# First pass in three single PSUM banks with a maximum for each, second pass in four

## The edit

The seven banks outside the context bank are dealt out anew: three single banks for the first pass and four for the second. Every maximum unit has a bank of its own, its own count in `m_done` and `reduced`, and its own reduction of up to 512 columns, where one reduction used to cover a pair. TensorE now waits for a free maximum bank ahead of each unit, not once a beat. The second pass is counted through all groups in a ring of four. The order of beats and value products stays. The diff, cut where only arguments change:

```diff
@@ -94,12 +94,12 @@
 EU = exp_units()
 NMU, NEU = len(MU), len(EU)
 NMP, NSP = NMU // PAIR, NEU // PAIR
-MBANKS, BANKS = 2, 3
+MBANKS, BANKS = 3, 4
 ERING = NEU // 2
 HEAD = 6
 TURN_UNIT = 28
 SLOTS = NEU + 1
-assert NMU % (PAIR * MBANKS) == 0 and RING3 * SLOTS % BANKS == 0
+assert MBANKS + BANKS == 7
 
 
 def slot_of(u):
@@ -291,9 +291,9 @@
         ps_qk = [[ps[:, w + (4 if n >= NT - MIXED else 0), :] for w in range(4)] for n in range(NT)]
         ps_xt = ps[:, 4:6, :]
         ps_v = ps[:, 6:8, :].rearrange("p b (h n) -> p (b h) n", n=D)
-        ps_m = [ps[:, 2 * a:2 * a + 2, :] for a in range(MBANKS)]
-        ps_s = [ps[:, 4 + a, :] for a in range(BANKS)]
-        ps_last = ps_s + [ps[:, a, :] for a in range(2 * MBANKS)]
+        ps_m = [ps[:, a, :] for a in range(MBANKS)]
+        ps_s = [ps[:, MBANKS + a, :] for a in range(BANKS)]
+        ps_last = [ps_s[((NG - 1) * SLOTS + a) % BANKS] for a in range(BANKS)] + ps_m
         ps_cx = ps[:, 7, :]
         ps_gu = [ps[:, 2 * a:2 * a + 2, :] for a in range(2)]
         ps_y = [ps[:, 4 + b, 0:D] for b in range(BLK)]
-        def score_bank(r, slot):
-
-            return ps_s[(r * SLOTS + slot) % BANKS]
-
-        def unit_bank(r, g, u):
...
-
-
-            return ps_last[u % len(ps_last)] if g == NG - 1 else score_bank(r, slot_of(u))
+        def max_bank(g, u):
+
+
+            return ps_m[(g * NMU + u) % MBANKS]
+
+        def score_bank(g, slot):
+
+            return ps_s[(g * SLOTS + slot) % BANKS]
+
+        def unit_bank(g, u):
+
+
+            return ps_last[u % len(ps_last)] if g == NG - 1 else score_bank(g, slot_of(u))
 
         def phase2_groups(body, first, last):
 
@@ -612,12 +617,12 @@
                 step = cols[-1] // P - cols[0] // P or 1
                 return blocks[:, cols[0] // P:cols[-1] // P + 1:step]
 
-            def max_matmul(r, i, p, o):
+            def max_matmul(r, g, i, p, o):
 
                 qb, k0, w, heads, diag = MU[PAIR * i + p]
                 assert heads[o] % PAIR == p
                 rows = slice(p * HALF, p * HALF + KROWS)
-                return nc.tensor.matmul(ps_m[i % MBANKS][:, p, o * w:(o + 1) * w],
+                return nc.tensor.matmul(max_bank(g, PAIR * i + p)[:, o * w:(o + 1) * w],
                                         qst[r][rows, heads[o] // PAIR, qb * P:(qb + 1) * P],
                                         kst[r][rows, heads[o] // PAIR, k0:k0 + w],
                                         start=(o == 0), stop=not diag, skip_group_check=True)
...
-            def free_score_bank(r, g, u):
+            def free_score_bank(g, u):
 
                 if g == NG - 1 and u >= BANKS:
                     if u < len(ps_last):
-                        pe.wait_ge(reduced, after(reduced, NMP * NG))
+                        pe.wait_ge(reduced, after(reduced, NMU * NG))
                     else:
                         pe.wait_ge(exp_done, after(exp_done, g * NEU + u - len(ps_last) + 1))
                     return
 
-                slot = slot_of(u)
-                if slot - BANKS == TURN_UNIT:
-                    pe.wait_ge(mx_split, g + 2)
-                before = (slot - BANKS) % SLOTS
-                passed = g * NEU if slot >= BANKS else (g - 1) * NEU
-                if before != TURN_UNIT:
-                    pe.wait_ge(exp_done, after(exp_done, passed + (before if before < TURN_UNIT else before - 1) + 1))
+                g_before, before = divmod(g * SLOTS + slot_of(u) - BANKS, SLOTS)
+                if before == TURN_UNIT:
+                    pe.wait_ge(mx_split, g_before + 2)
+                else:
+                    pe.wait_ge(exp_done, after(exp_done, g_before * NEU + (before if before < TURN_UNIT else before - 1) + 1))
 
             def beat(first, second):
 
@@ -656,7 +659,6 @@
                     t, r, g, i = first
                     if i == 0:
                         pe.wait_ge(stacks_landed[r], 2 * NP * PAIR * 16 * (t + 1))
-                    pe.wait_ge(reduced, after(reduced, g * NMP + i + 1 - MBANKS))
                     nm, masks = len(MU[PAIR * i][3]), MU[PAIR * i][4]
                 else:
                     nm, masks = 0, False
@@ -669,12 +671,14 @@
                 else:
                     ns, diags = 0, []
                 for k in range(PAIR):
+                    if first:
+                        pe.wait_ge(reduced, after(reduced, g * NMU + PAIR * i + k + 1 - MBANKS))
                     if second:
-                        free_score_bank(r2, g2, u + k)
+                        free_score_bank(g2, u + k)
                     for o in range(max(nm, ns)):
                         if o < nm:
-                            mm = max_matmul(r, i, k, o)
-                            if k and o == nm - 1 and not masks:
+                            mm = max_matmul(r, g, i, k, o)
+                            if o == nm - 1 and not masks:
                                 mm.then_inc(m_done, 1)
                         if o < ns:
                             mm = score_matmul(r2, g2, u + k, o)
@@ -684,13 +688,14 @@
                     cols = [(o + 1) * MU[PAIR * i][2] - P for o in range(nm)]
                     for half in range(2):
                         for p in range(PAIR):
-                            mm = masked(diagonal_blocks(ps_m[i % MBANKS][:, p], cols), mask_qk, p, half)
-                    mm.then_inc(m_done, 1)
+                            mm = masked(diagonal_blocks(max_bank(g, PAIR * i + p), cols), mask_qk, p, half)
+                            if half:
+                                mm.then_inc(m_done, 1)
                 if diags:
                     cols = [EU[u][o][4] for o in diags]
                     for half in range(2):
                         for k in range(PAIR):
-                            mm = masked(diagonal_blocks(unit_bank(r2, g2, u + k), cols), mask_kq, 1 - k, half)
+                            mm = masked(diagonal_blocks(unit_bank(g2, u + k), cols), mask_kq, 1 - k, half)
                             if half:
                                 mm.then_inc(s_done, 1)
 
...
@@ -991,16 +996,17 @@
 
             def pair_max(r, g, i):
 
-                dve.wait_ge(m_done, g * NMP + i + 1)
                 qb, k0, w, heads, _ = MU[PAIR * i]
                 h0, n = heads[0] // PAIR, len(heads)
-                dst = mx[r][:, :, h0:h0 + n, qb, k0 // 512]
-                nc.vector.tensor_reduce(dst, ps_m[i % MBANKS][:, :, 0:n * w].rearrange("p e (h k) -> p e h k", k=w),
-                                        AX.X, ALU.max).then_inc(reduced, 1)
+                for p in range(PAIR):
+                    dve.wait_ge(m_done, g * NMU + PAIR * i + p + 1)
+                    nc.vector.tensor_reduce(mx[r][:, p, h0:h0 + n, qb, k0 // 512],
+                                            max_bank(g, PAIR * i + p)[:, 0:n * w].rearrange("p (h k) -> p h k", k=w),
+                                            AX.X, ALU.max).then_inc(reduced, 1)
 
             def combine(r, g):
 
-                dve.wait_ge(reduced, after(reduced, (g + 1) * NMP))
+                dve.wait_ge(reduced, after(reduced, (g + 1) * NMU))
                 nc.vector.tensor_reduce(neg_mx[:], mx[r][:].rearrange("p e h i k -> p (e h i) k"), AX.X, ALU.max,
                                         negate=True).then_inc(mx_done, 1)
 
...
```

More of the change, by code:

```diff
@@ L630, in score_matmul @@
                 rows = slice(p * HALF, p * HALF + SROWS)
-                return nc.tensor.matmul(unit_bank(r, g, u)[:, col:col + w],
+                return nc.tensor.matmul(unit_bank(g, u)[:, col:col + w],
                                         kst[r][rows, h // PAIR, j * P:(j + 1) * P], qst[r][rows, h // PAIR, q0:q0 + w],
                                         start=(o == 0), stop=not diag, skip_group_check=True)
-            def free_score_bank(r, g, u):
+            def free_score_bank(g, u):
                 if g == NG - 1 and u >= BANKS:
                     if u < len(ps_last):
-                        pe.wait_ge(reduced, after(reduced, NMP * NG))
+                        pe.wait_ge(reduced, after(reduced, NMU * NG))
                     else:
@@ L727, in group, with free_score_bank_for_turn @@
                     elif kind == "turn" and ahead <= left:
-                        free_score_bank_for_turn(r, g)
-                        turn_max(g + 1, score_bank(r, TURN_UNIT))
-            def free_score_bank_for_turn(r, g):
+                        free_score_bank_for_turn(g)
+                        turn_max(g + 1, score_bank(g, TURN_UNIT))
+            def free_score_bank_for_turn(g):
                 pe.wait_ge(exp_done, after(exp_done, g * NEU + TURN_UNIT - BANKS + 1))
@@ L878, in exponentials @@
                         act.wait_ge(pv_done, after(pv_done, (g - 1) * NV + LAST_READ[(u + ERING) // HG] + 1))
-                    nc.scalar.activation(ering[:, u % ERING], unit_bank(r, g, u), ACT.Exp, scale=SCALE).then_inc(exp_done, 1)
```

(3 more changed lines are left out.)

## The program it belongs to

```python
xn = layernorm(x)                                  # x: (4, 1024, 256), float32
q, k, v = xn @ Wq, xn @ Wk, xn @ Wv                # 16 heads of 16
scores = einsum('bqhd,bkhd->bhqk', q, k)           # causal mask: -inf above the diagonal
attn = softmax(scores / 4)
attention = einsum('bhqk,bkhd->bqhd', attn, v).reshape(4, 1024, 256) @ Wo + bo
gate, up = xn @ lut[gate_idx].T, xn @ lut[up_idx].T    # 688 wide, table of 16 values
ffn = (silu(gate) * up) @ lut[down_idx].T
out = x + attention + ffn
```

## The kernel as it stood

| what | value |
|---|---|
| median of 3 runs | 791.21 us (789.78 to 792.88) |
| the profiled execution: its time, its span | 791.59 us, 789.8 us |
| TensorE matmul busy | 720.0 us, 91% |
| VectorE busy | 533.7 us, 68% |
| ScalarE busy | 440.4 us, 56% |
| GpSimd busy | 492.4 us, 62% |
| maxima (L998), VectorE | 320 instructions, 350.7 us |
| exponentials (L879), ScalarE | 576 instructions, 306.9 us |
| chain that ended last | PE 72%, ACT 8%, DVE 8%, DMA 7%, issue 3% |

### Its profile

One profiled execution on the slowest core, in us unless ns is written; L12 is line 12 of the kernel. 1 busy time (PEld: TensorE's weight loads), 2 busy tenths in 40 slices (PEclk: granted clock), 3 DMA queues, 4 the chain that ended last, 5 costly groups with the idle time before them and its releaser, 6 DMA issues.

```text
span 789.8 us, 16093 instructions
## 1 busy us (share of the span) xinstructions
PE 720.0 (91%) x6208; PEld 474.0 (60%) x6208; DVE 533.7 (68%) x657; ACT 440.4 (56%) x801; POOL 492.4 (62%) x187
## 2 busy tenths in 40 slices
PE   3998989898898898899899898888999999999998
PEld 2886655444444444444444444444468988998897
DVE  5677886777787777777777778778126654466353
ACT  3664426666677667667666667667942332324322
POOL 3530799999999999999999999000007441343220
PEclk9999987999999999999999999999999999999999
DMA  8899984526427516626625724700053334313400
GB/s 266 290 333 371 345 276 69 76 57 113 70 55 122 85 52 111 84 61 101 113 42 92 122 38 87 122 30 29 34 172 113 97 110 136 113 67 92 133 27 27
DMA packets 69824, 93.47 MB, mean 118 GB/s; under 512 B 24352, under 2 KB 47232, under 8 KB 69760
## 3 DMA queue, kind: packets, MB, share of 16 engines
q1 hardware_dynamic: 66048, 88.94, 46.1%
q10 hardware_dynamic: 3712, 3.67, 1.6%
HBM read 53.94 MB, written 38.01 MB: 116 GB/s over the span
## 4 chain that ended last, share of the span: by engine, by line
PE 72%; ACT 8%; DVE 8%; DMA 7%; issue 3%; SPq 1%; POOL 1%; DVEq 0%; ACTq 0%; POOLq 0%
PE ps L526 26%; PE ps L713 18%; PE ps L620 16%; ACT ering L879 8%; PE ps L606 5%; PE ps L631 5%; DVE mx L998 5%; DMA qk_parts<-parts 3%; DMA xin<-in_L_attn_x 2%; DMA context<-ctx_sb 1%; DMA per_sum<-one_over_sums 1%; SPq L408 1%; DVE xn L940 1%; DVE stat L926 1%; PE ps L699 0%
## 5 line engine op out<-in xcount | busy, mean ns | idle before, releaser
L998 DVE TENSOR_REDUCE mx<-ps 128x2 f32<-128x1024 f32 (+2 forms) x320 | 350.7, 1116 | 99.1 <-PE ps L606 54.3
L879 ACT ACTIVATE ering<-ps 128x512 f32<-128x512 f32 x576 | 306.9, 613 | 143.8 <-PE ps L606 111.1
L620 PE MATMUL ps<-kst,qst 48*128 48x512 f32 (+3 forms) x768 | 234.6, 408 | 47.9 <-ACT ering L879 30.5
L1158 POOL TENSOR_SCALAR lut_tmp<-idx,lut_b 128x1408 f32<-128x1408 int32 (+1 forms) x45 | 232.6, 5168 | 4.6
L620 PEld LDWEIGHTS ps<-kst,qst 48*128 48x128 f32 x768 | 113.1, 189 | 187.1 <-DVE mx L998 69.3
L631 PE MATMUL ps<-qst,kst 50*128 50x512 f32 (+3 forms) x768 | 222.0, 393 | 0.9 <-ACT ering L879 0.9
L713 PE MATMUL ps<-ering,vg 128*32 128x512 f32 (+3 forms) x1536 | 163.2, 513 | 1.0 <-ACT ctx_sb L885 0.5
L1160 POOL TENSOR_TENSOR wf<-wf,lut_tmp 128x1408 f32<-128x1408 f32 (+1 forms) x45 | 147.8, 3284 | 3.8
L631 PEld LDWEIGHTS ps<-qst,kst 50*128 50x128 f32 x768 | 112.7, 189 | 9.5 <-ACT ering L879 7.4
L897 ACT ACTIVATE gated<-ps 128x512 f32<-128x512 f32 (+1 forms) x48 | 28.6, 597 | 115.5 <-PE ps L526 115.5
L1054 DVE TENSOR_TENSOR hid<-ps,gated 128x512 f32<-128x512 f32 x40 | 27.7, 692 | 83.2 <-ACT gated L897 83.1
(11 more groups left out here) (88 smaller groups left out, 952.6 us busy)
## 6 DMA issues: line engine op xcount, KB each, us to landing
qk_parts<-parts SPq DMA_DIRECT2D x32, 512.0 KB, 8.3
qst<-qk_parts SPq DMA_DIRECT2D x96, 128.0 KB, 4.7
kst<-qk_parts SPq DMA_DIRECT2D x96, 128.0 KB, 7.1
context<-ctx_sb SPq DMA_DIRECT2D x16, 512.0 KB, 6.6
xn_turned<-xt SPq DMA_DIRECT2D x8, 512.0 KB, 8.4
v_rows<-v_sb SPq DMA_DIRECT2D x8, 512.0 KB, 7.1
vg<-v_rows SPq DMA_DIRECT2D x32, 128.0 KB, 6.2
xt<-xn_turned SPq DMA_DIRECT2D x8, 512.0 KB, 3.2
```

The costliest lines, as they stand in the source:

```text
L620: return nc.tensor.matmul(ps_m[i % MBANKS][:, p, o * w:(o + 1) * w], qst[r][rows, heads[o] // PAIR, qb * P:(qb + 1) * P], kst[r][rows, hea ...
L879: nc.scalar.activation(ering[:, u % ERING], unit_bank(r, g, u), ACT.Exp, scale=SCALE).then_inc(exp_done, 1)
L998: nc.vector.tensor_reduce(dst, ps_m[i % MBANKS][:, :, 0:n * w].rearrange("p e (h k) -> p e h k", k=w), AX.X, ALU.max).then_inc(reduced, 1)
L1158: then(nc.gpsimd.tensor_scalar(dst, idx[:, c0:c1], float(v), lut_b[:, v:v + 1], ALU.is_equal, ALU.mult))
```

## Measured

Slower: a run takes 1.3% more time than it did.

The changed kernel takes 802.9 us (median of 4 runs, 798.63 to 804.52), the kernel before 792.05 us (median of 4, 789.78 to 793.83). The ratio is 1.013, with a 95% interval of 1.008 to 1.0181: slower by 1.3%. The profiled execution took 801.73 us, with a span of 800.0 us.

A forecast was written before the change was run, and what follows sets the result against it. The prediction took TensorE's lockstep beats to be held by bank waits, handed from ScalarE's exponential to VectorE's reduction. A 12 us loss less about 6 us given back made net 6 us: 797 us, range 781 to 812.

The forecast's parts named there:

- slower as likeliest: Whole kernel: slower by over 0.5% had chance 0.50, within 0.5% 0.23, faster by over 0.5% 0.27.
- the stall is handed from ScalarE to VectorE: Attention stage, second half of a beat: the 1.40 us cycle on the exponential becomes 1.37 to 1.43 us on the reduction.
- the beat that the prediction took as its example: Attention stage: second score unit's matmul waited for the previous beat's first exponential; cycle 408.34 to 409.74, 1.40 us.
- the second reduction adds 0.16 us for every pair: VectorE's maxima: every pair pays the fixed part twice, 320 x 0.16 = 52 us more busy, about 88% in the stage.
- the beats whose scores have no mask: Some 4 beats in each of 14.7 groups, now held by 2 x 0.69 = 1.39 us, lose 0.2 us each: 12 us.
- beats with unmasked maxima and masked scores: In these beats VectorE may start on the first unit early, which gives back about 6 us.
- its net of 6 us: Whole kernel: 12 us lost at beats with unmasked scores, about 6 us given back, so 797 us.
- The case that the prediction made for a faster kernel: Attention stage: VectorE keeps up, about half of 30.5 us of waits go, 775 to 785 us; chance of faster 0.27.

## Afterwards

### Why the prediction came out as it did

The kernel became slower by 10.9 us (792.05 to 802.9 us), because the first pass was left with three single maximum banks in place of two double ones. (A beat is one step of TensorE; beats are numbered 0 to 19 by their pair of maxima, two units each, and beats 1 and 11 carry no score units.) TensorE fills two units a beat, so with three banks the second unit must wait for the first reduction of the beat before, while two double banks had let it run a whole beat ahead. With the rest as in the change, but three score banks both times, going from four maximum banks to three cost 823.59 - 794.46 = 29.1 us, 1.65 us in each group of heads; 1.44 us of that were lost at beats 1 and 11 and right around them (0.60 us at beat 1 and the turn of the maxima, 0.84 us at beats 10 to 12). The fourth score bank gave back about 823.59 - 802.9 = 20.7 us (the two were not timed side by side), 1.2 us a group. The second reduction for each pair, done alone in the kernel before, cost 0.15 us a group, and the whole kernel 1.0013 times the time (0.9985 to 1.0042). The signals, masks and releases unit by unit, with four maximum banks, add 0.05 us, as a balance: next to the kernel with only the reductions split, a group is 0.37 us late by beat 9, 0.24 us early by beat 12 and 0.05 us late at its end. In all 0.15 + 0.05 + 1.65 - 1.2 = 0.65 us a group, which is 29.05 to 29.70 us. With reductions over half the columns the changed kernel took 765.17 us, so its pace did run through the reductions.

The prediction was 797 us (781 to 812), slower as likeliest; 802.9 us was measured. Point by point:

- That the stall is handed from ScalarE to VectorE at nearly the same length: right, and a little shorter than forecast. In the beat that the prediction took as its example TensorE's cycle was 1.40 us on the exponential and became 1.31 us on the reduction (1.37 to 1.43 forecast). The chain that ended last shows the same: VectorE from 8% to 20%, ScalarE from 8% to 3%.
- That the second reduction adds 0.16 us for every pair, 52 us of busy time, and brings VectorE to 88%: mis-sized. Its busy time rose by 23.9 us (533.7 to 557.6), the maxima's by 21.6 us, or 0.07 us a pair, and its share in the middle stretch went to 80.1%. The fixed part had been taken from the recorded lengths of single instructions (1224 and 693 ns), but the end of one instruction overlaps the start of the next. The Trainium skill, Perfetto Trace Analysis, section Optimizing Scalar/DVE Operations, says as much: the profiled latency is about twice the overhead in engine-busy time, as its second half, the acknowledgement of the write, overlaps with the next instruction. The overlap is what this trace shows; the roughly 125 ns of busy time for an instruction that it states for VectorE on PSUM is above the 0.07 us measured here.
- That the beats whose scores have no mask cost 0.2 us each, 12 us in all: this step failed. Counted between second halves, beat 14 grew by 0.09 us, beat 17 shrank by 0.07 and beat 18 grew by 0.14, together 0.16 us a group or 2.4 us. Beats 13 and 19 grew by 0.10 and 0.07 us too, but about as much with four maximum banks (0.11 and 0.07), and no wait stands before their second halves, so that is not the hold that was forecast. Two back-to-back reductions take 1.28 us, not 1.39, and the 0.2 us had assumed that every such beat waits for both.
- That beats with unmasked maxima and masked scores give back 6 us, as VectorE may start on the first unit early: the size was about right, and the reason is half of it. Beats 7 and 9 became 0.24 and 0.34 us shorter, 0.58 us a group or 8.5 us. VectorE does start earlier: ahead of beat 7 its reduction begins 0.54 us after the first maximum matmul of beat 6 (391.01 to 391.55), where it was 0.77 us (382.41 to 383.18), and that is the 0.24 us of beat 7. But with three score banks, whether with three or four maximum banks, the same early start brought nothing: beats 7 and 9 took 0.09 to 0.10 us longer than before, held by the exponential. It took the fourth score bank to free them. The same section of the Trainium skill says that where VectorE or ScalarE isn't saturated but causes bubbles on another engine, breaking up instructions may let work be completed sooner; in these two beats the trace agrees only together with the fourth score bank, and over the whole kernel it was outweighed.
- Missed altogether: the two beats of a group that carry no score units, 1 and 11. No exponential had held them, so nothing was there to hand over. Before, TensorE ran through them on the double banks' slack. Now beat 1 stops for 0.4 us between its halves, and the turn of the maxima and the next beat come 0.65 us later. Beats 11 and 12 together cost 0.30 us. That is 0.95 us a group, 14 us in all, the largest single loss. The first group, whose first pass runs without any score units, took 3.2 us more (40.76 to 43.94 us), and 40.77 us with four maximum banks; it was not forecast either, and its beats were not taken apart.

So the forecast of the way and of the range held, but partly by luck: its net of 6 us had one loss of 12 us of which 2.4 us came, and lacked another of 14 us. The case that the prediction made for a faster kernel (775 to 785 us, if half of TensorE's waits went) did not come: the recorded idle time of TensorE's maximum matmuls did fall (47.9 to 34.2 us), but TensorE's busy time grew by 25.7 us (720.0 to 745.7 us) for the same matmuls, which overlap less in the records when they are held apart between the halves of a beat (the four of beat 11 cover 0.49 us before and 0.98 us after).

What stays open: four maximum banks together with four score banks would need a bank more than there is, so the cost of losing the fourth was measured with three score banks only. A kernel that orders the beats so that 1 and 11 carry score units too was not tried, nor was the change's bank deal with pairs reduced in one instruction.

### What to carry to other kernels

Count a ring of buffers in units of what one step of the producer takes: three single banks for a producer that takes two a step hold one step and a half, so half of every step waits for the step just before; four hold two. When a wait is moved from one consumer to another, look for the steps in which the old consumer held nothing; they are where the new wait costs in full. Read the price of splitting an instruction from back-to-back pairs in the timeline, not from the lengths of single ones.

### What the runs showed of the hardware

Two maxima of 512 columns back to back took 1.28 to 1.29 us, one of 1024 took 1.22 to 1.23 us. One of 512 is recorded with 685 ns on average, so the second of the two adds only 0.60 us. One such pair in the changed kernel:

```profile
410.32 1.29 DVE L1003 TENSOR_REDUCE mx<-ps 128x1 f32<-128x512 f32 x2 [0.51 <-PE ps L611]
```

The Trainium skill, Vector Engine (DVE) Microarchitecture Reference, section Measured stream behaviour on trn2, gives about 75 ns per instruction after overlap, measured on integer streams; the 21.6 us for 320 further instructions here, 0.07 us each on float32 out of PSUM, agree.

In the kernel with four single maximum banks and three score banks the second half of one beat (the sixth of a group) started 0.74 us after the first exponential of the beat before it began (379.72 to 380.46), in the kernel before 0.65 us (380.04 to 380.69). Between second halves, beats 3, 5, 7 and 9 all took 0.09 to 0.10 us longer there than before, while with the reductions split alone none did by more than 0.01 us. TensorE passes two waits ahead of such a unit instead of one; whether that is the cause was not tried.
